# GpSimd's wait for landed gathers at every second batch instead of every batch, and the engines' loops written out

## The chip, the cores and the metric

The kernel runs on one core of one Trainium2 chip. The metric is device time in microseconds (us) of one execution; lower is better. Five engines run their own instruction streams side by side: TensorE (PE), VectorE (DVE), ScalarE (ACT), GpSimd (POOL) and SyncE (SP). They are tied together by semaphores: an instruction adds to one, another engine waits until it has reached a number.

## What is computed

Four graph layers on 12,500 nodes of 64 features and 200,000 edges that are sorted by destination. Every layer normalises the nodes, reads one row of a node table for each edge (`h[src]`) and sums these rows by destination:

```python
def _L0_gnn_ref(x, edge_index, W1, b1, W2, b2):
    msg = jax.nn.relu(x[src])
    agg = jax.ops.segment_sum(msg, dst, num_segments=x.shape[0])
    ...
    def step(feat, _):                       # layer 1, four times
        transformed = jnp.einsum('nd,khd->knh', feat, W) + b[:, None, :]
        msgs = transformed[etypes, src]
        a = jax.ops.segment_sum(msgs, dst, num_segments=num_nodes)
        feat = _gru_cell(a, feat, w_ih, w_hh, b_ih, b_hh)
...
    edge_index = jnp.stack([src, dst])
    h = jnp.maximum(_layernorm(x, axis=-1), 0.0)
    x = x + _L0_gnn_ref(h, edge_index, L0_gnn_W1, L0_gnn_b1, L0_gnn_W2, L0_gnn_b2)
```

Layer 0 gathers once, layer 1 four times, layer 2 (a graph convolution) twice, layer 3 (an edge network with a batch norm over all edges) once: eight passes over all edges.

## The kernel before

**Stages.** The eight passes are called `GIN`, `GATED` (three of them), `MIXED`, `CONV`, `LAST` and `EDGE`. Each has a table in HBM; 128 edges are one row of edges, and one indirect DMA of GpSimd fetches the 128 table rows of one row of edges into `RINGF`, a ring of 30 batches of 10 rows of edges. A stage has 1563 such gathers in 157 batches (the last batch has 3).

**GpSimd** runs `gather(n, ...)` for stage after stage, which is written out by the host program. Gathers of even batches add to the semaphore `rows[0]`, those of odd batches to `rows[1]`. Ahead of batch b it waits until batch b-1 has landed, and from batch 30 on for `ring_free`, which says that the place in the ring is free again. Before a stage it waits for `table_ready`.

**SyncE** relays: `come` waits for a batch to land and adds to `batch_in`; `free(b)` waits until TensorE has done the groups that use batch b-30 and adds to `ring_free`. In stage `EDGE` GpSimd itself adds to `batch_in`, and waits for `e_joined` in place of `ring_free`.

**TensorE** sums rows by destination with one-hot matrices: 1660 visits of rows of edges to blocks of 128 nodes, in 166 groups of ten (`products`). Two groups make a *position*; 83 positions are a stage's groups. In each position there is also a slot, in which a finished chunk of 256 nodes goes through the dense part of the layer (`turn`, `gates`, `make`, `turn2` and others) on TensorE, VectorE and ScalarE and is sent to the next table. There are 132 slots, so 49 positions without groups follow the 83. A table of numbers says which chunk a slot takes (a spare one where none is ready), and after which slot the table is complete; GpSimd then starts the next stage while the other engines still go through their last, spare slots.

**VectorE** adds each group's sums into `A` (`sum_edges`, L1079) and makes the one-hot matrices.

**Loops.** `positions` writes out the first six positions (`PEEL`), loops over the others two at a time, and loops over the tail. `groups_in_fours` is the last part of the kernel, after all gathers: 166 groups, the first six and last four written out and the 156 between them looped by fours. There GpSimd runs two subtractions a group (L500, L505), VectorE three operations (L1358, L1366, L1371), ScalarE zeroes a place in PSUM (L669) and TensorE runs 30 matmuls (L712). Around waits that follow each other, `dve_go`, `pe_go` and `pool_go` are added to, and nobody waits for these three.

Of the kernel before, what the change touches and what calls it, by code (L numbers as in the profile page):

```python
# [35 lines left out]
PEEL = 6  # L36
# [34 lines left out]
def gnn_kernel(nc, x, dst_rows, src_cols, type_cols, row_ends, batch_ends, L0_W1, L0_b1, L0_W2, L0_b2, L1_Wt, L1_b,  # L71
# [15 lines left out]
    with ExitStack() as ctx:  # L87
# [143 lines left out]
        pool_go, pe_go, dve_go, act_go = sems("pool_go", "pe_go", "dve_go", "act_go")  # L231
# [38 lines left out]
        def positions(eng, span, *stages):  # L270
            def stages_at(p, i, r, tail):
                for lag, stage in stages:
                    odd = (r - lag) % 2
                    if isinstance(p, int):
                        if 0 <= p - lag < SLOTS:
                            stage(p - lag, odd, (p - lag) // 2, tail)
                    else:
                        stage(p - lag, odd, i + (r - lag - odd) // 2, tail)
# [8 lines left out]
            span(SPAN - 1)  # L287
            stages_at(SPAN - 1, SPAN // 2, 0, False)
            stages_at(SPAN, SPAN // 2, 1, True)
            with eng.Fori(SPAN // 2 + 1, SLOTS // 2) as i:  # L290
                for r in range(2):
                    stages_at(2 * i + r, i, r, True)
            for p in range(SLOTS, SLOTS + max(lag for lag, _ in stages)):
                stages_at(p, p // 2, p % 2, True)


        def groups_apart(eng, body):
            for h in range(2):
                body(h, h, 0)
            with eng.Fori(1, SPAN) as i:  # L300
                for h in range(2):
                    body(2 * i + h, h, i)

        def groups_in_fours(body):
            def of(eng):
                for g in range(6):
                    body(g, g % 2, g % HOLD, g // 2, g // HOLD)
                with eng.Fori(0, (GROUPS - 6) // HOLD - 1) as j:
                    for r in range(HOLD):
                        body(HOLD * j + 6 + r, r % 2, (6 + r) % HOLD, 2 * j + 3 + r // 2,  # L310
                             j + (6 + r) // HOLD)
                for g in range(GROUPS - HOLD, GROUPS):
                    body(g, g % 2, g % HOLD, g // 2, g // HOLD)
            return of
# [15 lines left out]
        def _(sp):  # L330
# [31 lines left out]
            for n in range(EDGE):  # L362
# [11 lines left out]
                with sp.Fori(0, RING // 2 - 1) as i:  # L374
# [37 lines left out]
            with sp.Fori(1, SPAN) as i:  # L412
# [29 lines left out]
        def _(pool):  # L442
# [71 lines left out]
        def _(act):  # L514
# [131 lines left out]
            with act.Fori(1, SPAN) as i:  # L646
# [35 lines left out]
        def _(pe):  # L682
# [32 lines left out]
            def products(n, width, slots, pitch):  # L715
                def group(p, h):
# [5 lines left out]
                    pe.sem_inc(pe_go, 1)  # L722
# [11 lines left out]
            def turn(n, width, lag):  # L734
                def stage(s, odd, i, tail):
                    pe.wait_ge(s_picked, n * SLOTS + s + 1)
                    pe.sem_inc(pe_go, 1)
                    if later(s) or n:
                        pe.wait_ge(s_copied, n * SLOTS + s)
                        pe.sem_inc(pe_go, 1)  # L740
# [685 lines left out]
```

## Time and profile before

| | |
|---|---|
| median of 3 runs | 19158.67 us (19156.12 to 19158.76) |
| the profiled execution | 19153.69 us |
| its span in the trace | 19151.8 us |
| instructions in the trace | 246466 |
| TensorE clock granted, mean | 0.607 of full speed |

The trace covers one execution. "Busy" is time in which an engine works; an engine may be idle because it waits for another (the releaser), for a DMA, or for its own sequencer ("issue"). The span starts a little after the device time does and ends a little before it, so the two differ by 1.9 us here.

### The profile page before, as it was taken

What the parts mean: (1) busy time and instruction counts of PE and PEld (TensorE: products, weight loads), DVE (VectorE), ACT (ScalarE), POOL (GpSimd) and SP (SyncE); (2) the same over time, 40 slices, a digit from 0 to 9 for tenths busy, and PEclk for the clock granted to TensorE, in tenths of its full rate; (3) what the DMA queues carried; (4) which work ended last, traced back from release to release, by engine and by line L of the source; (5) the groups of instructions that cost most, each with busy time, mean ns of one, the idle gap of its engine ahead of it and who ended that gap; (6) DMA issues with size and microseconds to landing.
All of it is one profiled execution on the core that took longest, in us unless ns stands there. A gap on an engine that the chain in (4) does not pass through costs nothing.

```text
span 19151.8 us, 246466 instructions
## 1 busy us (share of the span) xinstructions
PE 11124.3 (58%) x47510; PEld 8977.6 (47%) x47511; DVE 5562.4 (29%) x12785; ACT 2436.7 (13%) x6149; POOL 12250.8 (64%) x12861
## 2 busy tenths in 40 slices
PE   4555686556755567555765555644454444766665
PEld 3444454444544445444554444533343333666664
DVE  3222232223322233222332324321232222422237
ACT  0000120001100021000221115111100000100012
POOL 6666566666666666666666665666666666666667
PEclk9999999656655565555655555555555555555555
DMA  1111121111111111111211111211111111322236
GB/s 47 34 34 35 37 60 34 32 32 43 46 32 32 32 52 37 32 32 32 55 28 27 27 27 34 61 51 49 50 37 27 27 28 27 79 69 71 72 104 193
DMA packets 728211, 891.51 MB, mean 47 GB/s; under 512 B 251294, under 2 KB 353007, under 8 KB 727488
## 3 DMA queue, kind: packets, MB, share of 16 engines
q0 software_dynamic: 400544, 411.38, 11.5%
q10 hardware_dynamic: 237888, 299.21, 4.6%
q1 hardware_dynamic: 89568, 178.78, 2.9%
q14 instruction: 162, 1.33, 0.0%
q8 instruction: 49, 0.80, 0.0%
HBM read 590.99 MB, written 297.44 MB: 46 GB/s over the span
## 4 chain that ended last, share of the span: by engine, by line
POOL 55%; issue 23%; DMA 16%; SPq 2%; PE 2%; DVE 1%; DVEq 1%; ACTq 0%; ACT 0%; POOLq 0%
POOL RINGF L475 53%; DMA RINGF<-tab_gated,IDX 8%; DMA RINGF<-tab_gcn,IDX 3%; SPq L370 2%; DMA RINGF<-tab_edge,IDX 2%; DMA RINGF<-tab_gin,IDX 2%; PE ps L712 1%; POOL RINGF L500 1%; POOL RINGF L505 1%; DVEq L1094 0%; PE ps L708 0%; SPq L371 0%; ACTq L585 0%; DVE ps L1167 0%; DVE TEMP L1169 0%
## 5 line engine op out<-in xcount | busy, mean ns | idle before, releaser
L475 POOL DMA_INDIRECT RINGF<-tab_gated,IDX x6252 | 5900.3, 944 | 3351.9 <-issue 1753.0
L712 PE MATMUL ps<-RINGF,OH 128*128 (+1 forms) x28220 | 5558.0, 391 | 3427.2 <-SPq L367 3172.2
L712 PEld LDWEIGHTS ps<-RINGF,OH 128*128 128x128 f32 (+1 forms) x28220 | 5315.9, 295 | 4096.5 <-issue 4096.4
L475 POOL DMA_INDIRECT RINGF<-tab_gcn,IDX x3126 | 2949.9, 944 | 1690.6 <-issue 930.1
L1079 DVE TENSOR_TENSOR A<-A,ps 128x640 f32 x1162 | 953.8, 821 | 10133.8 <-PE ps L712 10133.8
L708 PE MATMUL ps<-ZERO 1*128 1x325 bf16 x2324 | 811.4, 450 | 2340.5 <-issue 2335.0
L475 POOL DMA_INDIRECT RINGF<-tab_edge,IDX x1563 | 1477.1, 945 | 847.1 <-issue 449.0
L475 POOL DMA_INDIRECT RINGF<-tab_gin,IDX x1563 | 1484.6, 950 | 826.9 <-issue 435.1
L1054 DVE TENSOR_TENSOR OH<-ps,DLOC 128x1280 f32<-128x1280 f32 x1162 | 1722.3, 1483 | 0.3
L708 PEld LDWEIGHTS ps<-ZERO 1*128 1x128 bf16 x2324 | 152.6, 99 | 2677.3 <-issue 2672.3
L850 PE MATMUL ps<-IDX,OH 128*128 (+1 forms) x3320 | 728.7, 352 | 637.1 <-ACT OH L642 637.1
L850 PEld LDWEIGHTS ps<-IDX,OH 128*128 128x128 f32 x3320 | 723.0, 332 | 655.2 <-issue 653.5
L572 ACT ACTIVATE TEMP<-ps 128x256 f32<-128x256 f32 x528 | 201.0, 381 | 6275.8 <-PE ps L793 6275.2
L806 PE MATMUL ps<-WT,TEMP 65*128 65x256 f32 x2112 | 918.7, 582 | 15.1 <-ACT TEMP L546 14.9
L793 PE MATMUL ps<-WG,TEMP 128*128 128x256 f32 x2112 | 902.9, 575 | 0.0
L745 PE MATMUL ps<-IDENT,TEMP 128*128 128x128 f32 (+1 forms) x1320 | 393.9, 397 | 820.3 <-DVE TEMP L1111 778.1
L546 ACT ACTIVATE TEMP<-ps 64x256 f32<-64x256 f32 x924 | 346.2, 375 | 4063.1 <-PE ps L762 3724.5
L762 PE MATMUL ps<-IDENT,TEMP 128*64 128x128 f32 x1848 | 539.4, 392 | 472.4 <-DVE TEMP L1139 194.7
L840 PE MATMUL ps<-A,TEMP 128*128 x3320 | 748.0, 423 | 8.0 <-DVE TEMP L1279 8.0
L745 PEld LDWEIGHTS ps<-IDENT,TEMP 128*128 128x128 f32 (+1 forms) x1320 | 169.5, 179 | 1236.1 <-issue 1233.5
L840 PEld LDWEIGHTS ps<-A,TEMP 128*128 128x128 f32 x3320 | 728.0, 333 | 8.8 <-issue 8.8
L1303 DVE TENSOR_TENSOR OH<-RINGF,ps 128x64 f32<-128x64 f32 x1660 | 236.1, 213 | 1569.8 <-POOLq L466 1375.3
(207 smaller groups left out, 8531.3 us busy)
## 6 DMA issues: line engine op xcount, KB each, us to landing
tab_gated<-TEMP ACTq DMA_DIRECT2D x528, 256.0 KB
RINGF<-tab_gated,IDX POOLq DMA_INDIRECT x6252
shorts<-TEMP ACTq DMA_DIRECT2D x166, 320.0 KB
TEMP<-dloc_dram SPq DMA_DIRECT2D x166, 320.0 KB, 4.3
kept<-OH SPq DMA_DIRECT2D x166, 320.0 KB, 2.4
RINGF<-kept SPq DMA_DIRECT2D x166, 320.0 KB, 3.3
OH<-shorts ACTq DMA_DIRECT2D x166, 320.0 KB, 3.3
RINGF<-tab_gcn,IDX POOLq DMA_INDIRECT x3126
```

The lines of the kernel that those rows point to most:

```text
L370: groups = sp.value_load(FREE[:, bass.ds(b - RING, 1)], min_val=1, max_val=GROUPS)
L475: nc.gpsimd.indirect_dma_start(out=RINGF[:, at:at + D], out_offset=None, in_=table, in_offset=bass.IndirectOffsetOnAxis(ap=index[:, k:k + ...
L708: nc.tensor.matmul(ps[:, base + k * BANK:base + k * BANK + HALF * PITCH], ZERO[:, 0:P], ZERO[:, 0:HALF * PITCH], start=True, stop=True)
L712: return nc.tensor.matmul(ps[:, base:][:, bass.ds(place, width)], onehots_, rows_, start=False, stop=False, skip_group_check=True)
L745: ins = nc.tensor.transpose(ps_t[0:width, k * P:(k + 1) * P], PICK[:, odd, k, 0:width], IDENT[:, :])
L762: ins = nc.tensor.transpose(ps_t2[0:D, k * P:(k + 1) * P], NEXT[:, odd, k, :], IDENT[:, :])
L793: ins = nc.tensor.matmul(ps_gate[odd][:, k, :], XG[:, odd, k * P:(k + 1) * P], WG[:, :], start=False, stop=False, skip_group_check=True)
L806: ins = nc.tensor.matmul(out_[:, k, :], XT[0:rows, odd, k * P:(k + 1) * P], weights, start=True, stop=True)
L840: ins = nc.tensor.matmul(ps_u[:, h, u // HALF, u % HALF, :], OTS[:, h, u, :], Af[:, D:][:, bass.ds(at[u], D)], start=True, stop=True)
L850: ins = nc.tensor.matmul(ps_stat[w][:, bass.ds(2 * g, 2)], table[:, h, u:u + 2, :].rearrange("p u f -> p (u f)"), MASK[:, bass.ds(g * GRP ...
L1054: return V.tensor_tensor(OH[:, h, :, :], ps_ramp[h].unsqueeze(1).broadcast_to([P, GRP, P]), cols.unsqueeze(2).broadcast_to([P, GRP, P]), A ...
L1079: ins = V.tensor_tensor(into, into, ps_g[:, h, :, :, 0:D], ALU.add)
```

## The change

In `gather`, GpSimd waits for landed batches only ahead of even batches b of 2 and up, and then for batch b-1. In `EDGE`, where it also tells VectorE of each batch, a second wait for batch b-1 stands ahead of the third gather of batch b, and `batch_in` is added to there. All loops (`Fori`) of the five engines are replaced by loops of the host program, so that the instructions stand one after another; the additions to `dve_go` and `pe_go` go.

```diff
         def positions(eng, span, *stages):
...
-            for p in range(PEEL):
-                span(p)
-                stages_at(p, p // 2, p % 2, False)
-            with eng.Fori(PEEL // 2, SPAN // 2) as i:
-                for r in range(2):
-                    span(2 * i + r)
-                    stages_at(2 * i + r, i, r, False)
...
+            for p in range(SLOTS + max(lag for lag, _ in stages)):
+                if p < SPAN:
+                    span(p)
                 for lag, stage in stages:
...
+                    if 0 <= p - lag < SLOTS:
+                        stage(p - lag, (p - lag) % 2, (p - lag) // 2, p >= SPAN)
...
             def of(eng):
...
+                for g in range(GROUPS):
                     body(g, g % 2, g % HOLD, g // 2, g // HOLD)
...
-                with sp.Fori(RING // 2 - 1, ODD_BATCHES - 1) as i:
+                for i in range(RING // 2 - 1, ODD_BATCHES - 1):
                     for h in range(2):
                         come(h, i * GRP + GRP)
                         free(2 * i + h + 2)
...
+
+                def landed(b, but=0):
+                    pool.wait_ge(rows[b % 2], turn * (16 * IN_ROWS[b % 2]) + (b // 2 + 1) * (16 * GRP) - 16 * but)
+
                 for b in range(BATCHES):
                     h = b % 2
-                    if b >= 1:
-                        pool.wait_ge(rows[1 - h], turn * (16 * IN_ROWS[1 - h]) + ((b + 1) // 2) * (16 * GRP))
-                        pool.sem_inc(batch_in if n == EDGE else pool_go, 1)
+                    if b >= 2 and b % 2 == 0:
+                        landed(b - 1)
+                        pool.sem_inc(pool_go, 1)
...
                     for k in range(b * GRP, min((b + 1) * GRP, ROWS)):
                         at = (k % RING_ROWS) * pitch
+                        if n == EDGE and b >= 1 and k % GRP == 2:
+                            landed(b - 1)
+                            pool.sem_inc(batch_in, 1)
...
                     pe.wait_ge(onehot[h], n * SPAN + p + 1)
-                    pe.sem_inc(pe_go, 1)
                     zero(base)
...
                         dve.wait_ge(product, n * GROUPS + g + 1)
-                        dve.sem_inc(dve_go, 1)
                         dve.wait_ge(sums, summed(n, p, False) - 2 + h)
```

GpSimd's instructions around batch 30 of the first stage. Before, one row is a gather with the semaphores it waits for, or nine that wait for none:

```order
L475 DMA RINGF<-tab_gin,IDX 128x64 [waits rows_other0]
L475 DMA RINGF<-tab_gin,IDX 128x64 x9
L475 DMA RINGF<-tab_gin,IDX 128x64 [waits rows_other1,ring_free]
L475 DMA RINGF<-tab_gin,IDX 128x64 x9
L475 DMA RINGF<-tab_gin,IDX 128x64 [waits rows_other0,ring_free]
```

In the changed kernel the same place reads:

```order
L450 DMA RINGF<-tab_gin,IDX 128x64 [waits rows_other1]
L450 DMA RINGF<-tab_gin,IDX 128x64 x19
L450 DMA RINGF<-tab_gin,IDX 128x64 [waits rows_other1,ring_free]
L450 DMA RINGF<-tab_gin,IDX 128x64 x9
L450 DMA RINGF<-tab_gin,IDX 128x64 [waits ring_free]
```

The waits for even batches (`rows_other0`) are gone, and batch 31 waits for its place in the ring alone.

GpSimd at the start of stage `EDGE`. Before:

```order
L475 DMA RINGF<-tab_edge,IDX 128x64 [waits table_ready]
L475 DMA RINGF<-tab_edge,IDX 128x64 x9
L475 DMA RINGF<-tab_edge,IDX 128x64 [waits rows_other0]
L475 DMA RINGF<-tab_edge,IDX 128x64 x9
L475 DMA RINGF<-tab_edge,IDX 128x64 [waits rows_other1]
```

In the changed kernel:

```order
L450 DMA RINGF<-tab_edge,IDX 128x64 [waits table_ready]
L450 DMA RINGF<-tab_edge,IDX 128x64 x11
L450 DMA RINGF<-tab_edge,IDX 128x64 [waits rows_other0]
L450 DMA RINGF<-tab_edge,IDX 128x64 x7
L450 DMA RINGF<-tab_edge,IDX 128x64 [waits rows_other1]
```

The wait for an even batch has moved two gathers down; the wait for an odd one stays at the batch's start.

VectorE in the last part (`groups_in_fours`), one group. Before, inside the loop:

```order
L1058 ISA
L1058 TENSOR_LOAD LISTS
L1058 ISA x2
L1355 REGISTER_ALU
L1358 ISA
L1358 TENSOR_TENSOR A<-A,ps 128x10x64
L1370 REGISTER_ALU
L1371 SCALAR_TENSOR_TENSOR RINGF<-RINGF 128x640
```

In the changed kernel:

```order
L1017 TENSOR_LOAD LISTS
L1017 ISA x2
L1292 ISA
L1292 TENSOR_TENSOR A<-A,ps 128x10x64
L1305 SCALAR_TENSOR_TENSOR RINGF<-RINGF 128x640
```

The register arithmetic that made the group's number and the wait's value is gone; the load of the block's number from `LISTS` stays.

## Rows read from the trace of the kernel before

**Rows 1.** The page: busy us by engine; the chain that ended last.

```profile
PE 11124.3 (58%) x47510; PEld 8977.6 (47%) x47511; DVE 5562.4 (29%) x12785; ACT 2436.7 (13%) x6149; POOL 12250.8 (64%) x12861
...
POOL 55%; issue 23%; DMA 16%; SPq 2%; PE 2%; DVE 1%; DVEq 1%; ACTq 0%; ACT 0%; POOLq 0%
POOL RINGF L475 53%; DMA RINGF<-tab_gated,IDX 8%; DMA RINGF<-tab_gcn,IDX 3%; SPq L370 2%; DMA RINGF<-tab_edge,IDX 2%; DMA RINGF<-tab_gin,IDX 2%; PE ps L712 1%; POOL RINGF L500 1%; POOL RINGF L505 1%; DVEq L1094 0%; PE ps L708 0%; SPq L371 0%; ACTq L585 0%; DVE ps L1167 0%; DVE TEMP L1169 0%
```

**Rows 2.** Timeline of GpSimd: start us, us, operation, idle before.

```profile
5006.85 0.94 POOL L475 DMA_INDIRECT RINGF<-tab_gated,IDX  x1 [2.69 <-DMA RINGF<-tab_gated,IDX]
5008.10 0.94 POOL L475 DMA_INDIRECT RINGF<-tab_gated,IDX  x1 [0.30 <-issue]
...
5018.10 0.94 POOL L475 DMA_INDIRECT RINGF<-tab_gated,IDX  x1 [0.30 <-issue]
5021.32 0.94 POOL L475 DMA_INDIRECT RINGF<-tab_gated,IDX  x1 [2.28 <-DMA RINGF<-tab_gated,IDX]
...
5050.43 0.94 POOL L475 DMA_INDIRECT RINGF<-tab_gated,IDX  x1 [2.36 <-DMA RINGF<-tab_gated,IDX]
```

**Rows 3.** Waits of GpSimd, whole span: us in total, times, longest us.

```profile
POOL RINGF L475 <- issue: 3567.3, 11262, 55.7
POOL RINGF L475 <- SPq L372: 2031.3, 853, 2.9
POOL RINGF L475 <- DMA RINGF<-tab_edge,IDX: 369.8, 151, 4.5
POOL RINGF L475 <- DMA RINGF<-tab_gated,IDX: 270.6, 115, 3.6
POOL RINGF L475 <- DMA RINGF<-tab_gcn,IDX: 207.3, 87, 2.9
POOL RINGF L475 <- DMA RINGF<-tab_gin,IDX: 66.1, 29, 2.4
```

**Rows 4.** Waits of TensorE for gathered rows, 4770 to 6980 us.

```profile
PE ps L712 <- SPq L367: 405.7, 55, 9.1
```

**Rows 5.** Timeline of TensorE: starts of positions in the loop (`GATED`), and in `CONV`.

```profile
5109.84 0.70 PE L708 MATMUL ps<-ZERO 1*128 1x325 bf16 x2 [3.59 <-issue]
...
5130.46 0.70 PE L708 MATMUL ps<-ZERO 1*128 1x325 bf16 x2 [4.11 <-issue]
...
12001.77 0.70 PE L708 MATMUL ps<-ZERO 1*128 1x325 bf16 x2 [2.95 <-DVE OH L1054]
...
12018.52 0.70 PE L708 MATMUL ps<-ZERO 1*128 1x325 bf16 x2 [2.52 <-issue]
...
12035.21 0.70 PE L708 MATMUL ps<-ZERO 1*128 1x325 bf16 x2 [2.65 <-issue]
...
12213.59 0.70 PE L708 MATMUL ps<-ZERO 1*128 1x325 bf16 x2 [3.81 <-issue]
...
12232.00 0.70 PE L708 MATMUL ps<-ZERO 1*128 1x325 bf16 x2 [3.62 <-issue]
```

**Rows 6.** Stretches, one core: length, busy (count) by engine, clock, DMA share, GB/s.

```profile
4699.00:6978.20 2279.20, 1396.00 (x5271) 1069.06 (x5270) 627.37 (x1340) 242.98 (x633) 1474.78 (x1563) 0.54 0.16 37
6978.20:7009.00 30.80, 25.92 (x100) 17.89 (x99) 13.68 (x49) 10.13 (x27) 0.00 (x0) 0.76 0.12 44
...
11602.00:11657.70 55.70, 35.17 (x111) 23.72 (x111) 25.31 (x92) 29.20 (x68) 0.01 (x1) 0.50 0.05 15
...
18587.30:19134.90 547.60, 297.79 (x4980) 271.73 (x4980) 396.98 (x496) 149.92 (x263) 415.47 (x332) 0.50 0.69 194
```

**Rows 7.** Waits of VectorE for batches in `EDGE`, 16300 to 18400 us.

```profile
DVE OH L1303 <- POOLq L466: 1241.2, 111, 12.4
```

**Rows 8.** Chain around a stage's end: start us, us, what.

```profile
4661.98 2.41 DMA RINGF<-tab_gated,IDX
...
4667.77 2.77 DMA RINGF<-tab_gated,IDX
4670.73 4.54 PE ps L712 x20
```

**Rows 9.** Timeline of GpSimd: the first gather of `CONV`.

```profile
11657.74 0.94 POOL L475 DMA_INDIRECT RINGF<-tab_gcn,IDX  x1 [55.73 <-issue]
```

**Rows 10.** Timeline of TensorE in the last part: written-out groups, then looped.

```profile
18592.50 1.78 PE L712 MATMUL ps<-RINGF,OH 128*128 128x64 bf16 x30 [11.67 <-POOL RINGF L500]
...
18601.58 1.78 PE L712 MATMUL ps<-RINGF,OH 128*128 128x64 bf16 x30 [1.24 <-POOL RINGF L500]
...
18900.70 1.82 PE L712 MATMUL ps<-RINGF,OH 128*128 128x64 bf16 x30 [1.89 <-ACT ps L669]
...
18913.86 1.81 PE L712 MATMUL ps<-RINGF,OH 128*128 128x64 bf16 x30 [1.89 <-ACT ps L669]
```

**Rows 11.** DMA queues of instructions, whole span (page): packets, MB, share.

```profile
q14 instruction: 162, 1.33, 0.0%
q8 instruction: 49, 0.80, 0.0%
```

**Rows 12.** The same queues, 2360 to 2740 us.

```profile
q8 instruction: 5, 0.08, 0.1%
q14 instruction: 8, 0.07, 0.1%
```

More of the change, by code:

```diff
@@ L35 @@
 SLOTS = SPAN + NCH
-PEEL = 6
 RING = 30
@@ L230, in gnn_kernel @@
             "centred", "squared", "varred", "rooted", "normed", "idx_set", "table_out")
-        pool_go, pe_go, dve_go, act_go = sems("pool_go", "pe_go", "dve_go", "act_go")
+        pool_go = sem("pool_go")
         weights_set, root_deg, more_clear, at_in = sems("weights_set", "root_deg", "more_clear", "at_in")
@@ L270, in positions @@
         def positions(eng, span, *stages):
-            def stages_at(p, i, r, tail):
+            for p in range(SLOTS + max(lag for lag, _ in stages)):
+                if p < SPAN:
+                    span(p)
                 for lag, stage in stages:
[L273 to L278, printed above, removed]
-            for p in range(PEEL):
-                span(p)
-                stages_at(p, p // 2, p % 2, False)
-            with eng.Fori(PEEL // 2, SPAN // 2) as i:
-                for r in range(2):
-                    span(2 * i + r)
-                    stages_at(2 * i + r, i, r, False)
[L287 to L302, printed above, removed]
+                    if 0 <= p - lag < SLOTS:
+                        stage(p - lag, (p - lag) % 2, (p - lag) // 2, p >= SPAN)
         def groups_in_fours(body):
             def of(eng):
[L306 to L312, printed above, removed]
+                for g in range(GROUPS):
                     body(g, g % 2, g % HOLD, g // 2, g // HOLD)
@@ L372, in free @@
                     sp.sem_inc(ring_free, 1)
-                with sp.Fori(0, RING // 2 - 1) as i:
+                for i in range(0, RING // 2 - 1):
                     for h in range(2):
                         come(h, i * GRP + GRP)
-                with sp.Fori(RING // 2 - 1, ODD_BATCHES - 1) as i:
+                for i in range(RING // 2 - 1, ODD_BATCHES - 1):
                     for h in range(2):
@@ L411, in _ @@
                 load_row(h, h)
-            with sp.Fori(1, SPAN) as i:
+            for i in range(1, SPAN):
                 for h in range(2):
@@ L645, in _ @@
                 square(h, h)
-            with act.Fori(1, SPAN) as i:
+            for i in range(1, SPAN):
                 for h in range(2):
@@ L856, in _ @@
             total_group(0, 0)
-            with pe.Fori(0, SPAN - 1) as i:
+            for i in range(0, SPAN - 1):
                 total_group(2 * i + 1, 1)
@@ L1186, in mix_last @@
                 dve.wait_ge(s_mix, at + 3)
-                dve.sem_inc(dve_go, 1)
                 dve.wait_ge(x_come[odd], i * 16 + 16)
@@ L1191, in mix_last @@
                 dve.wait_ge(s_cen, SLOTS + s + 1)
-                dve.sem_inc(dve_go, 1)
                 V.tensor_copy(feat, XS[:, odd, :, :])
@@ L1239, in edge_out @@
                 dve.wait_ge(s_made, LAST * SLOTS + s + 1)
-                dve.sem_inc(dve_go, 1)
                 dve.wait_ge(sent[odd], LAST * (8 * SLOTS) + i * 16)
@@ L1262, in _ @@
             for h in range(2):
-                dve.sem_inc(dve_go, 1)
                 dve.wait_ge(short_out[h], SPAN * 16)
@@ L1309, in _ @@
             join(0, 0, 0)
-            with dve.Fori(1, SPAN) as i:
+            for i in range(1, SPAN):
                 turned_onehots(2 * i, 0, i)
@@ L1349, in _ @@
                 dve.wait_ge(kept_out[h], SPAN * 16)
-                dve.sem_inc(dve_go, 1)
             def edge_add(g, h):
@@ L1355, in edge_add @@
                 dve.wait_ge(e_product, g + 1)
-                dve.sem_inc(dve_go, 1)
                 dve.wait_ge(e_added, g + 1)
```

35 lines of the change are left out of this document (removed).

## The prediction

> **What bounds the kernel now.** I read the chain of work that ended last first, because busy shares alone (GpSimd 64%, TensorE 58%) don't say who sets the end. It is GpSimd's gathers: 53% of the span is L475 itself, and the rest is mostly "issue" and the landing of those same gathers [rows 1]. TensorE's products have 1%. So a stage lasts as long as GpSimd needs for 1563 gathers, and the question is what stands between two gathers.
>
> GpSimd's timeline shows it. Within a batch one gather starts 1.25 us after the other (5006.85 to 5018.10 is nine steps, 11.25 us): 0.94 us of work and 0.30 us of issue. At every tenth gather the idle time is 2.3 to 2.7 us instead of 0.30, and three batches take 43.58 us, 14.53 each, where 10 x 1.25 is 12.5 [rows 2]. The reader is to see that the engine stands still there for nothing but the landing of what it has just issued.
>
> The waits of the whole span give the number [rows 3]. The waits put down to a DMA are 382 in number, 913.8 us. Those put down to SyncE's L372 are 853, 2031.3 us. I take the second kind for the same wait: L372 is the addition to `ring_free`, which SyncE makes right after it has seen the same batch land, and the mean is the same (2.38 against 2.39 us). Together 2945.1 us in 1235 waits, of the 8 x 156 = 1248 that the code has: 2.385 us each, or **2.08 us more than an ordinary 0.30 us gap**. None of GpSimd's waits of this view is for room in the ring.
>
> TensorE is not far behind. In a `GATED` stage it waits 405.7 us of 2210 for rows [rows 4]. It starts each stage late, since it first goes through the spare slots of the stage before, then catches up: unhindered, a position (two groups and a slot) takes 20.6 us in the loop (5109.84 to 5130.46) [rows 5], while GpSimd needs 2279.2 / 83 = 27.5 us for the same position [rows 6].
>
> **The change part by part.**
>
> *The halved waits.* A stage has 156 waits before and 78 after. In seven stages ahead of an odd batch nothing, or the place in the ring, is left to wait for. `free(b)` on SyncE follows `come(b-2)`, a batch that landed some 10 us earlier, so it does not wait for b-1. In `EDGE` the wait for an even batch moves two gathers down. The third gather would start 3.75 us after the last one of the batch before; with the wait it can start 0.94 + 2.39, about 3.3 us after it, so the move hides it with 0.4 us to spare. Its waits average 369.8 / 151 = 2.45 us and reach 4.5 us, so a few stay visible, some 10 us in all, which I leave in the bounds. What is queued behind each wait is only the next gather, and later the consumers; `batch_in` of `EDGE` comes 0.4 us later than now, and VectorE stands there 1241 of 2100 us waiting for it [rows 7], so it can take it. Removed: 8 x 78 = 624 waits x 2.08 = **-1298 us**. Bounds: the boundary without a landing wait may keep 0.1 us for the ring's wait (+62), and the waits that stay could be as long as the longest in the timeline, 2.69 us in place of 2.385 (+190). The batches of the timeline hold the ring's wait behind the landing and are no longer than the mean, so I take neither.
>
> *Does a burst of 20 land later than one of 10?* The last batch of a stage has three gathers. Its last one took 2.77 us from start to landing, and the last one of the ten before it took 2.41 us [rows 8]. The length of the burst does not show in it, and DMA's share is 0.16 [rows 6]. So I take the same wait.
>
> *TensorE's headroom.* Two batches will take 20 x 1.25 + 2.08 = 27.1 us, a position 157/2/83 x 27.1 = 25.6 us. TensorE's 20.6 is still less: it makes up 5.0 us a position where it made up 6.9. Even with the largest lag at a start, 344 us (below), that is 69 positions of 83, so it still catches up. The tightest place is `CONV`: GpSimd starts at 11657.74 [rows 9], TensorE's first position at 12001.77, 344 us later, and the first place comes free about 17 us after that. Thirty batches now last 436 us, and will last 406: the ring is 45 us short of full. Nothing.
>
> *Loops written out.* The kernel has its own comparison: the first six positions are written out already. In `CONV` a written-out position takes 16.7 us (12018.52 to 12035.21), a looped one 18.4 us (12213.59 to 12232.00) [rows 5]. So written out, TensorE is faster, and gets headroom that GpSimd's pace makes worthless. Off the path in the stages: 0. It counts in two places. First the last part, where GpSimd, TensorE and VectorE hand each group round: written out 3.03 us a group (18592.50 to 18601.58, three groups), looped 3.29 us (18900.70 to 18913.86, four) [rows 10]. 156 looped groups x 0.26 = **-40 us**. Bounds: 0, if it was only the filling of the pipeline; and GpSimd's own work, 2 x 415.47/332 = 2.50 us [rows 6], which would give -123. Second the gaps between stages, 31 to 56 us each [rows 6], in which three engines finish the last chunk. A tenth of slot time of perhaps half of each of seven gaps: **-10 us**, bounds 0 and -25.
>
> The Trainium skill (Advanced Engine Details and Errata, Control Flow Timing) prices a compare-and-branch at about 108 ns. By that alone the 39 rounds of the last part would give back 4 us and the time would be some 36 us above mine; the rows, at 0.26 us a group, hold register arithmetic and the extra additions as well, and I go by them.
>
> *Instructions.* Five engines now stream their program. Before, the two queues fetched 1.33 and 0.80 MB; a packet of the second has 16 KB [rows 11]. They fall where code is written out: five of these 16 KB packets in the 380 us around the first six positions of a `GATED` stage [rows 12]. GpSimd's gathers share the DMA engines with these packets. If the average packet falls in the way of a landing one time in ten and costs some tenths of a us, that is **+10 us**, bounds 0 and +60 (0.1 us for each of 624 waits).
>
> The Trainium skill (Runtime: NRT & Kernel Launch, Instruction fetch mechanics) says that a sequencer fetches the next block while it executes the current one and that straight code is preferred to branches. By that rule this term is 0; the faster written-out positions agree.
>
> **Sum.** 19153.7 (the profiled execution, span 19151.8) - 1298 - 40 - 10 + 10 = 17816; the median of the runs is 5 us above the profiled one, so **17,820 us**, 7.0% less.
>
> **The rivals.**
>
> *The wait comes back.* If landings were limited by the DMA engines' rate, a burst of 20 would leave twice the backlog and each of the 624 waits left would cost 4.16 us; or GpSimd waits for the ring ahead of odd batches. Either way 1298 us return, and 40 us of the last part remain: 19,120 us, no measurable change. For it: the trace puts two thirds of these waits down to SyncE's semaphore and not to a DMA, so the landing itself is inferred. Against it: the three-gather batch [rows 8] and DMA's share. Chance 0.04.
>
> *TensorE becomes the bound and the kernel slower.* Place: the written-out positions, if TensorE's sequencer or VectorE's starves on its instructions. GpSimd's new pace is 25.6 us a position; from there on the gain shrinks, and above 27.5 us (20.6 + 6.9) it is a loss. At 29 us it is 7 x 83 x 1.5 = +870 us: 20,030 us. For it: written out, TensorE's program grows from 4419 to 39857 rows and VectorE's from 2737 to 25942. Against it: written-out positions are faster by 1.7 us. Chance 0.03.
>
> *TensorE or the ring takes part of it.* A position between 25.6 and 27.5 us, or the ring full at the starts of stages, or all waits dearer by more than 0.3 us: 18,080 to 19,100. Chance 0.08.
>
> *More than I count.* The last part falls to GpSimd's 2.5 us a group, and the gaps by a third: below 17,690. Chance 0.05.
>
> **How the numbers follow.** My forecast has 0.80, and its own range is the terms' bounds: 17,820 less 83 (last part) and less 15 (gaps), so about 17,700 with a little for rounding; above, 40 + 10 + 62 + 50, and half of the 190 for dearer waits, so 18,080. Range 17,690 to 18,080. 0.2% is 38 us, about what a measurement of this kernel can tell from no change. Faster by over that: 0.80 + 0.05 + 0.08 = 0.93. Within: the first rival, 0.04. Slower: 0.03.
>
> **What the profile after would show.** GpSimd's line: about 625 long waits instead of 1248, of 2.4 us still; in `EDGE` an idle of 0.3 us ahead of most third gathers; pairs of batches 27.1 us apart; a stage of 1563 gathers 2115 us long. TensorE's wait for rows falls from 405 us a stage to about 340 (164 less of stage, some 100 less of its own work) and does not vanish. The last part takes about 508 us instead of 547.6. The prediction is wrong if waits of GpSimd for the ring appear, if the waits left are much over 2.4 us, if 1.25 us between gathers changes, or if TensorE's written-out position takes over 21 us.

## The result and the profile after

| | before | after |
|---|---|---|
| median, 8 runs each, same chip | 19155.93 us (19155.25 to 19159.15) | 17829.86 us (17827.88 to 17835.14) |
| ratio | | 0.9308, 95% interval 0.9298 to 0.9318 |
| the profiled execution, its span | 19153.69, 19151.8 us | 17850.77, 17849.0 us |
| instructions in the trace | 246466 | 196992 |

The change makes the kernel 1326 us faster, 6.9%. The forecast was 17,820 us in a range of 17,690 to 18,080. The profiled execution of the changed kernel is 20 us above its other runs. Where two traces are compared below, that is a part of the difference, and a second profile of the same kernel (experiment `e12_changed_again`) stands beside it. GpSimd's busy time is 12339.5 us in that one and 12355.6 here, so 16 of the 20 us are work that ran a little longer. The experiments ran on several chips, on which the kernel before has medians from 19,144 to 19,175 us; each ratio is taken against the kernel before on its own chip.

The page after: busy us by engine, the chain that ended last, and the two instruction queues (packets, MB, share).

```profile
PE 11029.2 (62%) x47510; PEld 8988.5 (50%) x47510; DVE 5635.6 (32%) x12784; ACT 2417.2 (14%) x6148; POOL 12355.6 (69%) x12861
...
q8 instruction: 492, 8.06, 0.2%
q14 instruction: 555, 4.55, 0.1%
...
POOL 61%; issue 24%; DMA 10%; PE 3%; SPq 1%; DVE 1%; DVEq 0%; ACT 0%; ACTq 0%; POOLq 0%
```

Against [rows 1] the chain's share of DMA falls from 16% to 10%, and GpSimd and issue together rise from 78% to 85%: the same engine bounds the kernel, with less standing still. Against [rows 11] the two queues move 12.6 MB of instructions where they moved 2.1.

GpSimd's waits over the whole span (us in total, times, longest us):

```profile
POOL RINGF L450 <- issue: 3694.6, 11815, 49.4
POOL RINGF L450 <- SPq L340: 997.9, 405, 4.6
POOL RINGF L450 <- DMA RINGF<-tab_edge,IDX: 210.9, 139, 4.4
POOL RINGF L450 <- DMA RINGF<-tab_gated,IDX: 170.5, 70, 4.0
...
POOL RINGF L450 <- DMA RINGF<-tab_gcn,IDX: 133.6, 52, 3.9
POOL RINGF L450 <- DMA RINGF<-tab_gin,IDX: 40.3, 16, 4.9
```

This answers to [rows 3]. In the seven stages ahead of `EDGE` there are 405 + 70 + 52 + 16 = 543 long waits, which is 7 x 78 less three. No more waits have appeared, so the ring is never full. But they are longer: 1342.3 / 543 = 2.47 us, where the same four kinds without `EDGE` were 2575.3 / 1084 = 2.376 us.

The timeline of GpSimd, one pair of batches of a `GATED` stage:

```profile
5018.86 0.95 POOL L450 DMA_INDIRECT RINGF<-tab_gated,IDX  x1 [2.44 <-SPq L340]
...
5030.11 0.95 POOL L450 DMA_INDIRECT RINGF<-tab_gated,IDX  x1 [0.30 <-issue]
5031.37 0.95 POOL L450 DMA_INDIRECT RINGF<-tab_gated,IDX  x1 [0.31 <-issue]
...
5045.88 0.94 POOL L450 DMA_INDIRECT RINGF<-tab_gated,IDX  x1 [2.32 <-SPq L340]
```

Twenty gathers 1.25 us apart, no stall at the tenth (5031.37), then 2.32 us of idle: 27.02 us a pair where [rows 2] has 29.06 for two batches. The stretches of [rows 6], in the same columns:

```profile
4394.10:6515.40 2121.30, 1367.73 (x5267) 1071.19 (x5265) 629.09 (x1339) 239.22 (x633) 1477.76 (x1563) 0.54 0.17 41
6515.40:6542.90 27.50, 23.82 (x109) 18.79 (x108) 14.10 (x50) 10.25 (x29) 0.00 (x0) 0.81 0.14 50
...
10814.30:10863.70 49.40, 36.13 (x115) 24.63 (x114) 25.76 (x94) 29.28 (x68) 0.00 (x0) 0.50 0.06 17
...
17328.90:17827.50 498.60, 297.05 (x4935) 270.26 (x4936) 492.26 (x494) 143.53 (x263) 497.78 (x332) 0.50 0.68 215
```

A `GATED` stage takes 2121.30 us instead of 2279.20, two gaps 27.50 and 49.40 instead of 30.80 and 55.70, the last part 498.60 instead of 547.60. In it VectorE's busy time rose from 397 to 492 us and GpSimd's from 415 to 498, all of the stretch, for the same number of operations; that is taken up below.

TensorE's waits for rows in that stage answer to [rows 4]: they rose from 405.7 us.

```profile
PE ps L687 <- SPq L335: 463.7, 88, 9.4
```

**Where the time went.** From GpSimd's timeline I added up the eight stages (first gather to last), the seven gaps between them and the last part, for each kernel's profiled execution:

| us | stages | gaps | last part |
|---|---|---|---|
| before | 18268.4 | 232.1 | 538.4 |
| after | 17032.7 | 209.3 | 496.1 |
| after, second profile | 17009.7 | 209.1 | 497.5 |
| `e1_waits_only` | 16949.8 | 234.3 | 538.5 |
| `e2_loops_only` | 18329.1 | 208.2 | 495.8 |

The three differences of after to before are -1235.7, -22.8 and -42.3, in all -1300.8 of the 1302.9 us between the two profiled executions.

### The profile page after: what moved, and what is told of

It reads as the page before. It is cut to its first block, busy times and chain, and to the rows that moved or that the text cites. A ratio compares the mean times of both kernels' runs of the same rounds, so it can differ in the third digit from the quotient of the medians.

```text
span 17849.0 us, 196992 instructions
## 1 busy us (share of the span) xinstructions
PE 11029.2 (62%) x47510; PEld 8988.5 (50%) x47510; DVE 5635.6 (32%) x12784; ACT 2417.2 (14%) x6148; POOL 12355.6 (69%) x12861
## 4 chain that ended last, share of the span: by engine, by line
POOL 61%; issue 24%; DMA 10%; PE 3%; SPq 1%; DVE 1%; DVEq 0%; ACT 0%; ACTq 0%; POOLq 0%
POOL RINGF L450 58%; DMA RINGF<-tab_gated,IDX 4%; DMA RINGF<-tab_gcn,IDX 2%; DMA RINGF<-tab_edge,IDX 2%; POOL RINGF L475 2%; DMA RINGF<-tab_gin,IDX 1%; POOL RINGF L480 1%; PE ps L687 1%; SPq L338 1%; PE ps L767 1%; PE ps L738 0%; PE ps L716 0%; PE ps L743 0%; PE ps L730 0%; PE ps L683 0%
## 5 line engine op out<-in xcount | busy, mean ns | idle before, releaser
L811 PE MATMUL ps<-IDX,OH 128*128 128x2 f32 x3320 | 732.2, 353 | 523.3 <-ACT OH L617 523.3
L767 PE MATMUL ps<-WT,TEMP 65*128 65x256 f32 x2112 | 870.1, 557 | 13.4 <-ACT TEMP L521 13.4
L756 PEld LDWEIGHTS ps<-WG,TEMP 128*128 128x128 f32 x2112 | 622.9, 295 | 120.1
```

The costliest lines, as they stand in the source:

```text
L756: ins = nc.tensor.matmul(ps_gate[odd][:, k, :], XG[:, odd, k * P:(k + 1) * P], WG[:, :], start=False, stop=False, skip_group_check=True)
L767: ins = nc.tensor.matmul(out_[:, k, :], XT[0:rows, odd, k * P:(k + 1) * P], weights, start=True, stop=True)
L811: ins = nc.tensor.matmul(ps_stat[w][:, bass.ds(2 * g, 2)], table[:, h, u:u + 2, :].rearrange("p u f -> p (u f)"), MASK[:, bass.ds(g * GRP ...
```

## The experiments

### The two halves alone

`e1_waits_only` has only the change of GpSimd's waits, and all loops as before. `e2_loops_only` has all loops written out, and the old wait at every batch:

```diff
-                    if b >= 2 and b % 2 == 0:
-                        landed(b - 1)
-                        pool.sem_inc(pool_go, 1)
+                    if b >= 1:
+                        pool.wait_ge(rows[1 - h], turn * (16 * IN_ROWS[1 - h]) + ((b + 1) // 2) * (16 * GRP))
+                        pool.sem_inc(batch_in if n == EDGE else pool_go, 1)
...
-                        if n == EDGE and b >= 1 and k % GRP == 2:
-                            landed(b - 1)
-                            pool.sem_inc(batch_in, 1)
```

Expected of the first:

> The kernel before with the new waits in the gather routine alone; loops and the additions to semaphores stay. If the gain is the halved waits: 624 waits at 2.08 us less, about 1298 us less than before, 17,858 us, and the waits that stay have 2.39 us. If the waits that stay are dearer because a burst has 20 gathers, they have 2.47 us and the time is about 17,910. If they were dearer in the changed kernel because of the instructions that are fetched, 17,858 holds. Rival, the gain is that of the written-out loops: within 100 us of before, 19,060 to 19,156.

Expected of the second:

> The changed kernel with the old waits, one per batch. Theory: only the last part (42 us) and the gaps between stages (23 us) are gained, 19,090 us. Rival, fetched instructions delay landings by the 0.09 us by which the waits that stayed were longer: 1248 waits at 0.09 us give back 112 us, 19,200 us, slower than before. Rival, the loops are the gain: under 18,500.

Measured: 17838.67 us (17837.15 to 17840.88, 4 runs), ratio 0.9318 (0.9303 to 0.9334), and 19135.78 us (19130.15 to 19151.7, 10 runs), ratio 0.9996 (0.9986 to 1.0006). The first is 19 us under its theory, the second 46 us above its own. The waits are the whole gain, and writing out the loops is no change that can be measured. The table shows why it isn't: with the old waits it saves 24 us in the gaps and 43 in the last part, and **loses 61 in the stages**. GpSimd's waits in `e1_waits_only` and in `e2_loops_only`:

```profile
POOL RINGF L482 <- SPq L372: 977.6, 411, 3.0
...
POOL RINGF L482 <- DMA RINGF<-tab_gated,IDX: 145.7, 63, 2.7
POOL RINGF L482 <- DMA RINGF<-tab_gcn,IDX: 124.0, 53, 2.8
POOL RINGF L482 <- DMA RINGF<-tab_gin,IDX: 36.3, 16, 2.4
```

```profile
POOL RINGF L443 <- SPq L340: 2060.5, 841, 4.5
...
POOL RINGF L443 <- DMA RINGF<-tab_gated,IDX: 330.7, 140, 4.3
POOL RINGF L443 <- DMA RINGF<-tab_gcn,IDX: 164.0, 70, 3.1
...
POOL RINGF L443 <- DMA RINGF<-tab_gin,IDX: 78.2, 33, 3.4
```

With loops kept the mean wait is 1283.6 / 543 = 2.36 us, none over 3.0. Written out, with the old waits, it is 2633.4 / 1084 = 2.43, some over 4. The extra 0.053 us in 1084 waits is 58 us, the loss of the stages. So the waits that stay are dearer in the changed kernel because of the other half of the change.

### What makes the waits dearer

Two causes were in play: the instruction packets, of which there are now many more, and the moments at which ScalarE sends a finished chunk to a table (256 KB, `tab_gated<-TEMP` and the like). `e4_incs_kept` is written out like the changed kernel, but keeps the additions to `dve_go` and `pe_go`, so it separates the loops from the additions:

```diff
                     pe.wait_ge(onehot[h], n * SPAN + p + 1)
+                    pe.sem_inc(pe_go, 1)
...
                         dve.wait_ge(product, n * GROUPS + g + 1)
+                        dve.sem_inc(dve_go, 1)
```

> The changed kernel with the additions to dve_go and pe_go put back between waits; everything is written out. Theory, the looped code's register arithmetic and branches cost what was gained in the last part and the gaps: same as the changed kernel, 17,830 us within 10. Rival, the additions cost it: the last part takes 535 us instead of 496 and the whole 17,870 to 17,890.

Measured: 17808.2 us (17798.95 to 17809.9, 4 runs), ratio 0.9301 (0.9285 to 0.9316). That is below the 10 us around 17,830 that I gave, but the interval of the ratio holds the changed kernel's 0.9308, so the runs alone don't part the two. In the traces its stages (16975.4) are 57 us shorter than those of after and 34 shorter than in its second profile, with the same loops written out; its mean wait ahead of `EDGE` is 1300.5 / 543 = 2.40 us. Its stages are 26 us longer than those of `e1_waits_only`. So written-out code alone doesn't make the waits as long as 2.47.

`e7_pe_written` is `e1_waits_only` with TensorE alone written out; `e8_pe_looped` is the rest: SyncE, VectorE, ScalarE and GpSimd's last part written out, TensorE looped. Both keep the additions to `dve_go` and `pe_go`. In each, `positions` and the last part are replaced by written-out versions on the engines named; the line of TensorE's last part in `e7_pe_written`:

```diff
-            groups_in_fours(sum_group)(pe)
+            fours_written(sum_group)(pe)
```

> As e1_waits_only, but TensorE alone is written out; the other engines keep their loops. If TensorE's instruction packets of 16 KB on the DMA engines make the remaining waits longer, these have 2.45 us or more in place of 2.36 and the stages together last about 17,020 us in place of 16,950. If it is the packets of the other engines, the waits stay at 2.36 us. The last part gains a part of 42 us at most.

> The complement: SyncE, ScalarE, VectorE and GpSimd's last part written out, TensorE looped as before. If TensorE's 16 KB packets lengthen the waits, these are back at 2.36 us and the stages at 16,950 us; if it is the 8 KB packets of the others, they stay at 2.45 us or more and about 17,020 us.

Measured: 17808.03 us (17802.31 to 17811.35), ratio 0.9302 (0.9286 to 0.9317), and 17835.36 us (17833.51 to 17836.94), ratio 0.9315 (0.93 to 0.9331), 4 runs each. The stages of both are 10 us longer than those of `e1_waits_only` (16959.5 and 16959.0). Neither forecast came: no half has waits of 2.45 us (they are 2.38 and 2.37) or stages of 17,020 us. If instruction packets cost the 83 us (60 in the second profile) by their number, the two halves would have to add up to it; they add up to 19, near the 26 of `e4_incs_kept`, which has both halves and the additions. Two profiles of the changed kernel differ by 23 us in their stages, so 10 us is no more than a bound.

`e12_changed_again` is the changed kernel without an edit, measured again:

> The changed kernel once more, on the chip of the next two, for their comparison: a ratio to before of 0.9308 within 0.0015, and GpSimd's waits that stay of about 2.45 us, as in the first run.

Measured: 17829.92 us (17826.16 to 17833.61, 4 runs), ratio 0.9313 (0.9298 to 0.9329). The stages are 60 us longer than those of `e1_waits_only` again, and the dear waits fall in the same two stages, `GIN` and `CONV`: these are 18 and 21 us longer than in `e1_waits_only` (2140.0 for 2121.7, 2137.6 for 2116.3), 40 of the 60 us. So it isn't chance from run to run. The other 20 us are spread over the other stages, and no run separates them.

The timeline shows the moment. GpSimd and ScalarE's queue in the changed kernel, then in `e4_incs_kept`, same place of `GIN`:

```profile
830.06 0.94 POOL L450 DMA_INDIRECT RINGF<-tab_gin,IDX  x1 [0.30 <-issue]
830.46 0.34 ACTq L573 DMA_DIRECT2D tab_gated<-TEMP  x1
832.55 0.34 ACTq L566 DMA_DIRECT2D x_gin<-XS  x1
833.82 0.95 POOL L450 DMA_INDIRECT RINGF<-tab_gin,IDX  x1 [2.82 <-SPq L340]
```

```profile
828.22 0.94 POOL L451 DMA_INDIRECT RINGF<-tab_gin,IDX  x1 [0.30 <-issue]
829.15 0.34 ACTq L574 DMA_DIRECT2D tab_gated<-TEMP  x1
831.17 0.34 ACTq L567 DMA_DIRECT2D x_gin<-XS  x1
831.47 0.94 POOL L451 DMA_INDIRECT RINGF<-tab_gin,IDX  x1 [2.31 <-SPq L341]
```

In the first the send is issued 0.40 us after the last gather of the pair, and the next gather starts 3.76 us after it. In the second it is 0.93 us after, and the next gather starts after 3.25. I sorted all such waits of `GIN` and `CONV` by the moment of the first transfer that ScalarE's queue issued in the 3 us behind the gather. In `GIN` this is `tab_gated<-TEMP` (256 KB), but `x_gin<-XS` (64 KB) in `e2_loops_only` and before; in `CONV` it is mostly `shorts<-TEMP` (320 KB). The table gives the mean from the start of the last gather ahead of the wait to the start of the next, with the number of waits:

| kernel, stage | no send within 3 us | send 0 to 0.5 us after | send 0.5 to 1.0 us after | send 1.0 to 1.5 us after |
|---|---|---|---|---|
| after, `GIN` | 3.30 us (51) | **4.07 (21)** | 3.66 (6) | none |
| after, second profile, `GIN` | 3.29 (51) | **4.04 (22)** | 3.59 (5) | none |
| `e2_loops_only`, `GIN` | 3.29 (81) | **3.51 (61)** | 3.33 (9) | 3.30 (1) |
| `e4_incs_kept`, `GIN` | 3.29 (51) | none | 3.35 (23) | 3.50 (4) |
| `e1_waits_only`, `GIN` | 3.28 (48) | none | 3.32 (2) | 3.31 (25) |
| before, `GIN` | 3.30 (85) | 3.32 (1) | 3.26 (3) | 3.29 (64) |
| after, `CONV` | 3.32 (31) | 3.51 (6) | **4.07 (28)** | 3.30 (3) |
| `e4_incs_kept`, `CONV` | 3.32 (31) | 3.82 (5) | 3.32 (23) | 3.48 (2) |
| `e1_waits_only`, `CONV` | 3.31 (35) | 3.61 (6) | 3.33 (5) | 3.30 (7) |

Without a send the landing takes 3.3 us in every kernel. A send right behind the last gather puts 0.2 to 0.8 us on top, least where it has 64 KB. The third column holds both sides of the edge: 25 of the 28 sends of `CONV` in after come 0.5 to 0.7 us behind the gather and give 4.16 us, those of `e4_incs_kept` nearly all 0.8 us and more behind it and give 3.3. The sends come at the pace of the positions and GpSimd's waits at the pace of the batches. TensorE waits for rows, and ScalarE's sends follow TensorE, so both run at one pace, and a send lands on the same moment of a pair again and again: 21 times of 78 in `GIN` after, never in `e1_waits_only`. Writing out the loops and leaving out the additions made ScalarE's send come some 0.8 us earlier against the gathers (from 1.0 to 1.5 after them to 0.3 to 0.5); with the additions kept it came in between, at 0.7 to 1.0. In `GIN` 21 x 0.77 + 6 x 0.36 = 18 us, and the stage is some 20 us longer than a `GATED` one. I moved no send alone, so this is a strong relation in five kernels, one of them profiled twice, and not a proof by one edit.

### Where the wait should stand

`EDGE` has its wait ahead of the third gather. `e3_third` does so in all stages and at every batch, and `e5_second` puts it ahead of the second:

```diff
-                    if b >= 2 and b % 2 == 0:
-                        landed(b - 1)
-                        pool.sem_inc(pool_go, 1)
...
-                        if n == EDGE and b >= 1 and k % GRP == 2:
+                        if b >= 1 and k % GRP == 2:
                             landed(b - 1)
-                            pool.sem_inc(batch_in, 1)
+                            pool.sem_inc(batch_in if n == EDGE else pool_go, 1)
```

> The changed kernel with no wait at the start of a batch: ahead of the third gather of every batch GpSimd waits for the batch before, in all stages. Theory: the landing takes 3.3 us from the last gather's start and the third gather starts 3.75 us after it anyway, so all 624 waits of 2.17 us over an ordinary gap vanish: 1350 us less, 16,480 us, a stage of about 1960 us; TensorE's wait for rows is down to some 100 to 200 us a stage. Rival, TensorE or the ring becomes the bound: waits of GpSimd for the ring, 16,700 us and more. Rival, without a moment in which all has landed, landings fall behind: long idle times ahead of third gathers, 17,000 us and more.

> As e3_third, but the wait for the batch before stands ahead of the second gather of every batch. If a landing is seen 3.33 us after the last gather's start whatever is queued meanwhile, the second gather is held until then, 0.83 us after its ordinary place at 2.5 us: 1248 x 0.83 = 1036 us above e3_third, 17,680 us. Rival, a wait costs a restart of its own of about 2 us wherever it stands: 1248 x 2.08 us above e3_third, 19,240 us.

Measured: 16645.64 us (16642.2 to 16661.2, 4 runs), ratio 0.8697 (0.8683 to 0.8712), and 17585.13 us (17583.98 to 17586.28, 2 runs), ratio 0.9185 (0.9167 to 0.9203). With all 1248 waits kept and only moved, the kernel is 1184 us faster than the changed one: what a wait costs is set by what GpSimd may issue between the last gather and the wait, not by how many waits there are. `e5_second` confirms the price of one wait: the second gather could start 2.50 us after the last, the landing takes 3.3, and its waits of all stages, 1367.1 us in 1230, are 1.11 us, 0.81 over the ordinary gap. Its time is 95 us under the 17,680 that I expected, because that sum set out from `e3_third` and took its stalls and late third gathers (below) along at full size; here the stalls are 1.13 us over the gap each, and no third gather is late. The first group is of `e3_third`, the second of `e5_second`:

```profile
POOL RINGF L447 <- issue: 3738.4, 11566, 51.0
...
POOL RINGF L447 <- DMA RINGF<-tab_gated,IDX: 160.4, 503, 1.9
```

```profile
POOL RINGF L447 <- DMA RINGF<-tab_gated,IDX: 677.1, 615, 2.9
```

In `e3_third` a wait is 160.4 / 503 = 0.32 us, an ordinary gap. But `e3_third` is 166 us above the 16,480 that I expected. Its timeline has the reason, a stall that is no landing (the two stalls of the fence are 138.7 us apart):

```profile
2511.18 0.94 POOL L447 DMA_INDIRECT RINGF<-tab_gated,IDX  x1 [0.30 <-DMA RINGF<-tab_gated,IDX]
2512.43 0.94 POOL L447 DMA_INDIRECT RINGF<-tab_gated,IDX  x1 [0.30 <-issue]
2515.02 0.94 POOL L447 DMA_INDIRECT RINGF<-tab_gated,IDX  x1 [1.65 <-issue]
...
2653.75 0.94 POOL L447 DMA_INDIRECT RINGF<-tab_gated,IDX  x1 [1.66 <-issue]
```

Once in 110 gathers, at the fourth gather of a batch, right behind the one that waits, the idle time is 1.65 us, 1.35 over the ordinary gap, and put down to "issue". There are 13 or 14 in a stage, 107 in all: 154 us over ordinary gaps, and 46 third gathers that a late landing delays add 31. So the theory that all waits vanish held but for these, and the stall was its missing term. TensorE's wait for rows was off too, 313.5 us in a `GATED` stage and not 100 to 200.

The stall isn't new. It stands in the trace of the kernel before, smaller, at the fourth gather of every eleventh batch (first two lines, 160.5 us or 110 gathers apart), and in stage `EDGE` of the changed kernel (third line):

```profile
2714.34 0.94 POOL L475 DMA_INDIRECT RINGF<-tab_gated,IDX  x1 [0.65 <-issue]
...
2874.85 0.94 POOL L475 DMA_INDIRECT RINGF<-tab_gated,IDX  x1 [0.66 <-issue]
```

```profile
15848.97 0.95 POOL L450 DMA_INDIRECT RINGF<-tab_edge,IDX  x1 [1.65 <-issue]
```

Its size goes by where the wait for a landing stands ahead of that fourth gather. Three gathers ahead (before, 92 times) it is 0.36 us over the ordinary gap, two ahead (`e5_second`, 107 times) 1.13, one ahead (`e3_third`, 107 times) 1.44. In the stages of after ahead of `EDGE`, where only even batches wait, it comes once in 220 gathers: the batches without a wait skip it.

Is it the streamed instructions? `e9_best` keeps the loops of the stages, has the wait of `e3_third`, and writes out only the last part (`groups_in_fours`) on all engines:

> The stages looped, GpSimd's wait ahead of every third gather, and the last part written out. From e3_third (16,646 us): the stages lose what fetched instructions cost (some 20 us in all, since few landings are waited for), the gaps are longer by 25 us, the last part stays near 496 us: 16,640 us, within 20. A stall of GpSimd every 110 gathers stays, 1.4 us each, 110 of them, about 160 us. If these stalls come from the written-out programs' instruction packets they go, and it is 16,490 us. Rival, looped TensorE cannot keep up with a position of 23.6 us: waits for the ring, 16,750 us and more.

Measured: 16645.36 us (16639.98 to 16647.55, 4 runs), ratio 0.8694 (0.868 to 0.8709), the same as `e3_third`. The stall is there with its period, 138.75 us:

```profile
3201.12 0.94 POOL L494 DMA_INDIRECT RINGF<-tab_gated,IDX  x1 [1.64 <-issue]
...
3339.87 0.94 POOL L494 DMA_INDIRECT RINGF<-tab_gated,IDX  x1 [1.65 <-issue]
```

So the streamed instructions of the other engines aren't the cause. GpSimd's own gathers are written out in every kernel, so this run doesn't exclude its own instructions; but in the 10 us ahead of either of these two stalls the trace has no packet of an instruction queue. `e11_third_incs` asked whether the additions that `e4_incs_kept` keeps matter once the landing is hidden:

> As e3_third (all written out, wait ahead of every third gather), but with the additions to dve_go and pe_go put back. In e4_incs_kept against the changed kernel the stages were 57 us shorter with them. Theory A, the additions hold back the engines' DMAs and loads a little, so landings are less disturbed: the waits hide here, so at most 15 us are left, 16,630 us. Theory B, what was seen was the profile of one run or the chip: the same as e3_third, 16,646 within 10. Rival, the additions cost time in the last part: 16,670 us or more.

Measured: 16655.07 us (16645.51 to 16659.12, 4 runs), ratio 0.8698 (0.8683 to 0.8712). They don't, within the 10 us of theory B. The last kernel moves the wait two gathers further down, to the fifth. A first form (`e10_fifth`) did so in full batches alone, so the short last batch of a stage, with three gathers, had no wait at all; that kernel deadlocks and has no time. `e13_fifth` waits there ahead of the stage's last gather:

```diff
-                        if b >= 1 and k % GRP == 2:
+                        if b >= 1 and k == min(b * GRP + 4, ROWS - 1):
                             landed(b - 1)
```

> As e3_third, but the wait for the batch before stands ahead of the fifth gather of every batch (the third of the last, short one). If the stall of 1.65 us every 110 gathers belongs to the queue (a number of gathers issued), it stays at 110 gathers, 14 in a stage, and the time is that of e3_third less the few third gathers that a late landing delayed: 16,620 us. If it belongs to the wait's place two gathers late, it moves with it or goes: without it 16,490 us.

Measured: **16463.03 us** (16462.77 to 16463.3, 2 runs), ratio 0.8586 (0.8561 to 0.8611): faster than the changed kernel by 7.7%, and than the one before by 14.1%. GpSimd's timeline, every one of 17 starts 1.25 us behind the last:

```profile
4599.89 0.94 POOL L447 DMA_INDIRECT RINGF<-tab_gated,IDX  x1 [0.31 <-issue]
...
4619.86 0.94 POOL L447 DMA_INDIRECT RINGF<-tab_gated,IDX  x1 [0.30 <-issue]
```

The stall is all but gone: in the whole trace 6 fourth gathers are late, by 5 us together. A stage takes 1952 us, which is 1563 x 1.249. GpSimd's own 12338.0 us of work and its issue gaps are the bound now, and TensorE still waits for rows in a `GATED` stage (4047 to 6000 us):

```profile
PE ps L684 <- SPq L335: 297.3, 56, 6.8
```

## Why the prediction was right, and where it was off

**The bound and the price of a wait: right.** GpSimd stands still for the landing of what it has just issued, 2.08 us over an ordinary gap, and 624 waits fewer were to give 1298 us. `e1_waits_only` measures this term alone: the stages are 1318.6 us shorter, and the medians on its own chip, where the kernel before is 12 us faster, are 1305 us apart. The working took all gathers within a batch as 1.25 us apart; the fourth of every eleventh batch was 0.36 us later in the very trace that it read, 34 us in all, which mattered little here and much in `e3_third`. A burst of 20 lands no later than one of 10 (2.36 us against 2.376). Reading the 853 waits put down to SyncE as waits for the landing was right too: half of them are gone with it.

**The moved wait in `EDGE`: right in size.** The forecast had some 0.3 us of idle ahead of most third gathers and some 10 us for the few that stay visible. In after 88 of its gathers wait long: the 78 at odd batches' landings that were to stay, and 10 others. Of these four are third gathers (1.0 to 2.0 us idle, 4.7 over ordinary gaps in all), and six are fourth gathers with the stall of 1.65 us and more (8.6 in all), which the forecast didn't have. The other third gathers start an ordinary gap behind the one before.

**The step that was mis-sized: "Instructions", +10 us.** The stages of after are 82.9 us longer than those of `e1_waits_only` (60 in the second profile). That is at the bound of +60 that I gave in one profile and above it in the other, six to eight times the +10 of the sum. Packets that delay landings can be no more than a part: with all loops written out and the additions kept, `e4_incs_kept` has 26 us. For the rest the sorted waits point to the phase, that is the moment of ScalarE's sends against the ends of GpSimd's bursts; it explains 40 of the 60 us, by relation and not by an edit of its own. The profile before had a hint of that kind, waits of up to 4.5 us in a mean of 2.45 [rows 3]. I used it for `EDGE` alone and didn't ask what stretched them.

**The last part: right in size (-42 for -40), and the bound was wrong.** `e7_pe_written` has 496.0 us there, `e8_pe_looped` 538.5, so the loop that counted is TensorE's, which looped takes 3.29 us a group. Written out, it waits for GpSimd every 3.0 us. Starts of TensorE's groups in the last part, after:

```profile
17601.73 1.81 PE L687 MATMUL ps<-RINGF,OH 128*128 128x64 bf16 x30 [1.23 <-POOL RINGF L475]
17604.73 1.78 PE L687 MATMUL ps<-RINGF,OH 128*128 128x64 bf16 x30 [1.19 <-POOL RINGF L475]
```

I gave 2.50 us, GpSimd's own work, as the lower bound, which would have saved 123 us. The groups of instructions in the last part, in the changed kernel (17400 to 17800 us) and then in `e8_pe_looped` (17350 to 17750), show why it can't be reached; mean ns is the second number behind the bar:

```profile
L475 POOL TENSOR_TENSOR RINGF<-RINGF 128x640 bf16<-128x640 f32 x134 | 245.4, 1831 | 0.0
...
L1305 DVE SCALAR_TENSOR_TENSOR RINGF<-RINGF 128x640 f32<-128x640 f32 x133 | 215.4, 1619 | 0.0
L480 POOL TENSOR_TENSOR RINGF<-RINGF 128x640 f32<-128x640 f32 x134 | 167.4, 1249 | 0.0
```

```profile
L522 POOL TENSOR_TENSOR RINGF<-RINGF 128x640 bf16<-128x640 f32 x122 | 152.8, 1253 | 0.0
L1393 DVE SCALAR_TENSOR_TENSOR RINGF<-RINGF 128x640 f32<-128x640 f32 x122 | 112.1, 919 | 0.0
```

The same two operations take 1.25 and 0.92 us where the loop of TensorE holds the engines apart, and 1.83 and 1.62 us where it doesn't: VectorE's operation with two inputs in SBUF and GpSimd's subtraction now want to run at the same time, and one holds up the other. GpSimd has 1.83 + 1.25 = 3.08 us a group by these rows (497.78 / 166 = 3.00 over the whole part) and is never idle. The Trainium skill (SBUF — State Buffer, SBUF: two separate sides) says that VectorE and GpSimd share one pair of ports as an exclusive lock, and that a VectorE operation with two SBUF inputs takes it against a GpSimd one that reads SBUF; both lengthened rows agree.

**The gaps: -22.8 for -10**, right in sign and inside the bounds of 0 and -25.

**TensorE's headroom: right, but a sign after was wrong.** The ring never fills. I forecast that TensorE's waits for rows would fall to about 340 us a stage; they rose to 463.7. Written out, an unhindered `GATED` position takes 18.2 us, not the 20.6 of the loop [rows 5]; its starts in after:

```profile
4785.09 0.72 PE L683 MATMUL ps<-ZERO 1*128 1x325 bf16 x2 [2.43 <-issue]
...
4803.27 0.72 PE L683 MATMUL ps<-ZERO 1*128 1x325 bf16 x2 [2.45 <-issue]
```

The 77 positions that were looped have 2.4 us less of work each, some 185 us. The waits are what is left of the stage: 405.7 - 158 + 185 = 433, and measured 463.7, so even more work was saved than these rows show. I had allowed 100 us, from the 1.7 us of a `CONV` position. It costs nothing, since this wait is off the chain.

**The sum.** Predicted -1298 + 10 - 10 - 40 = -1338; measured in the profiled executions -1318.6 + 82.9 - 22.8 - 42.3 = -1300.8. The median of the runs, 17829.86, is nearer to the forecast than that because the profiled execution is 20 us slow. With the second profile the terms are -1318.6 + 59.9 - 23.0 - 40.9 = -1322.6: the first is 21 us more than forecast and the gaps 13 more, the second 50 less, so that the sum came within 10 us of the median is in part luck. Of the rivals, the returning wait, TensorE as the bound and the full ring did not come. Only "all waits dearer" came in small, 0.1 us where that rival needed 0.3.

## What to carry to other kernels

Price a wait for one's own transfers by what the engine may still issue before it: here a landing takes 3.3 us and a gather 1.25, and the wait moved four gathers down (instead of ahead of the batch's first) costs nearly nothing, which is worth twice as much as leaving out half of the waits. When an engine is freed, look at which operations will now run side by side, and at their durations in the stretches where they already do. Writing out loops gains where the looped engine is in the chain, and here its net gain was below what can be measured.

## What the runs showed of the hardware that was not expected

**A stall each 110 gathers.** At the fourth gather of every eleventh batch GpSimd starts late, by 0.36 us with the wait for a landing three gathers ahead of it, 1.13 with two, 1.44 with one, and hardly ever with the wait behind it, ahead of the fifth; with loops kept or written out alike. What it is stays open: the streamed instructions of the other engines are excluded by `e9_best`, and the number 110 is no number of the program (batches have 10 gathers, the ring 300).

**Durations follow the neighbour.** VectorE's 0.92 us operation took 1.62 us and GpSimd's 1.25 us one 1.83 us when side by side, so a busy share of 100% may hold work that isn't there alone.

**Phase.** A transfer of 256 KB issued 0.3 to 0.5 us behind the start of a gather goes with a landing 0.8 us later, one of 64 KB with 0.2 us, and from 0.8 us behind it on nothing is seen. Nearly the same code with slightly other timing met this 21 times in a stage or never.

**Issue pacing is fixed.** Apart from that stall and the waits, the gathers start 1.25 us apart in all kernels, with 2 or 12 MB of streamed instructions: 0.94 of work and 0.30 of issue.
